# A decoder layer on one core: the starts and ends of all queues written out in an order of their own, output stage in 18 units

## The chip, the cores and the metric

The kernel runs on one core of a Trainium2 chip. The metric is the device time of one execution in microseconds, as the median of several runs. TensorE (PE in the profile) multiplies into PSUM, VectorE (DVE), ScalarE (ACT) and GpSimd (POOL) work element by element, and SyncE (SP) issues the DMAs. Each engine has a queue of its own that runs strictly in order; the queues meet only in semaphores.

## What is computed

x is 128 sequences x 64 tokens x 128 features in fp32, that is 8192 tokens. Three sublayers, each with a residual and a layer norm behind it:

```python
x = _layernorm(x + attn(x, ...))            # two heads of causal linear attention with exp features,
                                            # norm, then an MLP 128 -> 512 -> 128 with relu
x = _layernorm(x + retention(x, ctx, ctx))  # rotated q and k, decay mask, no softmax
x = _layernorm(x + ffn(x, ...))
# ffn:
def step(c, xt):                            # 128 steps, one per sequence, c is 64 x 128
    ft = sigmoid(xt @ wf.T + c @ uf.T + bf)
    it = sigmoid(xt @ wi.T + c @ ui.T + bi)
    gt = tanh(xt @ wc.T + c @ uc.T + bc)
    return ft * c + it * gt
h = tanh(einsum('tbi,oi->tbo', x, wo) + c_final @ uo.T + bo)
```

The recurrence runs along the axis of the 128 sequences, so its steps depend on each other one after the other, and the last layer's output needs the final state. No output row can therefore be finished before the last step.

## The kernel before, in words

**Tiling.** The tokens are cut into 32 blocks of 256 tokens (two tiles of 128), and each block holds four steps of the recurrence. Each engine has a function body(i) that calls small named functions, each for a block of its own age: in body(i) TensorE projects block i (project_vqk, project_z), attends and transposes for block i-1 (turn_features1, attention_scores, attend, turn_u), runs the MLP of i-2 (first_layer, second_layer), the retention of i-3 (keys, retained_values, turn_x1, queries, retention_scores), retention_output, turn_x2, the gates of x and step 0 of i-4, and steps 1 to 3 of i-5. So five to six blocks are in flight. The order inside body is written by hand and is the same for every i; a call whose block does not exist is left out by live(). The first bodies (0 to 5 on TensorE and VectorE, 0 to 6 on ScalarE, 0 to 4 on GpSimd) and the last (from 30, 31 or 29) are emitted from the same body outside of a loop; the middle is a hardware loop of three or four blocks per turn.

**A step of the recurrence.** TensorE adds the state's product to the candidate and to both gates (L367, six passes), ScalarE takes tanh of candidate, input gate and forget gate (L912, L917, L922 for step 0 and so on), and VectorE makes gain, the kept part and the new state (for step 1 L1164, L1169, L1179; for step 3 L1282, L1292, L1297), which the next step on TensorE waits for.

**Precision.** Large products are made of three passes over rounded parts (L361, L362, L363: low x high, high x low, high x high). The combined weights are therefore split into high and low parts at the start: ScalarE makes the high part, VectorE the low part. All preparation is tied to one place each: front_parts behind x_high(0) on ScalarE and ahead of everything on VectorE, late_parts behind keep_features1(0) and u_moments(0), and so on.

**Start.** SyncE loads seven matrices of 128 columns in one transfer, then xT of block 0, the constants (320 KB) and the other weights (1285 KB). TensorE makes, per head, the products with omega (L352, L353) and av x ao (L354), and waits for both halves of the split before its first projection.

**Output stage.** Behind the last step, the 64 tiles are taken in 16 groups of four: out = LN(x2 + tanh(x2 wo + state part)). TensorE makes tokens_part (L389, eight passes) and state_part (L722, two passes of 512 columns with the sum of bias and state product split in two), in four banks. ScalarE takes tanh (L1050). VectorE adds three tiles (L1491), GpSimd the fourth (L1695). VectorE makes statistics (L1515) and moments (L1497), GpSimd adds epsilon and takes the power -0.5 (L1700, L1702), VectorE makes the bias -mean x rstd (L1503) and scales one tile (L1508), ScalarE three (L1056). SyncE stores each group of 256 KB. ScalarE, VectorE and GpSimd loop over four groups per turn.

## Time and profile before

| | us |
|---|---|
| median of 3 runs | 569.39 (568.7 to 570.42) |
| the profiled execution | 570.55 |
| its span, first to last instruction | 568.8 |
| PE busy | 527.0 (93%) |
| DVE busy | 459.7 (81%) |
| ACT busy | 442.3 (78%) |
| POOL busy | 326.5 (57%) |

Busy times of different engines overlap, and a share of the whole span hides that start, middle, drain and output stage have different limits; the windows in the rows below cut the span by stage. Clock is the granted TensorE clock: 1.00 stands for 2.4 GHz, 0.50 for 1.2 GHz, and a value between them is the mean of a stretch with both. In a timeline, a line may hold several instructions (x2), and the bracket names what ended the engine's idle time.

### The profile page before, as it was taken

Reading aid. Unit: us, or ns where it says so; the run is one execution under the profiler, and the core shown is the slowest. Engines: PE = TensorE matmul, PEld = TensorE weight load, DVE = VectorE, ACT = ScalarE, POOL = GpSimd, SP = SyncE. Lnnn points to the kernel's source line nnn. Section 1 sums busy time; section 2 is a strip of 40 time slices with the busy share of each in tenths; the row PEclk is TensorE's granted clock in tenths of the full one; section 3 lists DMA queues with packets and bytes.
Section 4 is the critical chain, followed back from the end, with each engine's and each line's share of the span. In section 5 each row is a group of like instructions: output and inputs, shape, how many; then the busy total and the mean of one; then the engine's idle time right before and its main releaser. Section 6 shows DMA issues by size and latency. Waiting matters only on the chain.

```text
span 568.8 us, 13397 instructions
## 1 busy us (share of the span) xinstructions
PE 527.0 (93%) x4056; PEld 495.9 (87%) x4056; DVE 459.7 (81%) x1866; ACT 442.3 (78%) x1387; POOL 326.5 (57%) x568
## 2 busy tenths in 40 slices
PE   5699999999999999999999999999999999877860
PEld 4488999999999999999999999999999999767650
DVE  2568888888888888888888888888888888643796
ACT  3577888888888888888888888888888887732486
POOL 1236666656656566565556656665666656630685
PEclk9899999999999999999999999999999999977995
DMA  5102110111111111111111111001111100000133
GB/s 185 37 21 65 39 39 26 25 38 37 37 37 37 37 37 37 37 37 37 37 37 31 33 37 36 21 26 37 37 37 37 39 30 20 11 0 1 37 129 131
DMA packets 21196, 23.40 MB, mean 41 GB/s; under 512 B 2353, under 2 KB 18738, under 8 KB 21042
## 3 DMA queue, kind: packets, MB, share of 16 engines
q1 hardware_dynamic: 21170, 23.08, 13.4%
q8 instruction: 13, 0.21, 0.2%
q14 instruction: 13, 0.11, 0.1%
HBM read 18.88 MB, written 4.19 MB: 41 GB/s over the span
## 4 chain that ended last, share of the span: by engine, by line
PE 85%; DVE 4%; ACT 4%; POOL 4%; issue 2%; DMA 1%; POOLq 0%; DVEq 0%; ACTq 0%
PE gate_banks L367 14%; PE bank L361 8%; PE bank L362 8%; PE bank L363 8%; PE bank L615 5%; PE bank L573 4%; PE gate_banks L593 4%; PE banks L484 3%; PE banks L441 3%; PE bank L410 3%; PE bank L417 3%; PE banks L433 3%; PE banks L492 3%; PE bank L634 2%; PE banks L452 2%; PE bank L372 2%
## 5 line engine op out<-in xcount | busy, mean ns | idle before, releaser
L367 PE MATMUL gate_banks<-state,gate_u 128*128 128x64 f32 x768 | 103.0, 271 | 2.9 <-DVE state L1179 2.1
L367 PEld LDWEIGHTS gate_banks<-state,gate_u 128*128 128x128 f32 x768 | 98.4, 195 | 4.4 <-DVE state L1179 2.6
L1596 POOL TENSOR_TENSOR x_lo<-x1T,x_hi 128x256 fp32r<-128x256 f32 x32 | 23.5, 734 | 45.3 <-ACT x1T L825 45.3
L1139 DVE TENSOR_SCALAR x<-bank,mv,rstd 128x128 f32<-128x128 f32 x128 | 43.6, 401 | 2.0 <-POOL rstd L1585 2.0
L361 PE MATMUL bank<-sw_hi,x_lo 128*128 128x512 f32 x96 | 41.2, 429 | 1.6 <-issue 1.6
L1608 POOL TENSOR_TENSOR x_lo<-x2T_all,x_hi 128x256 fp32r<-128x256 f32 x32 | 23.5, 733 | 31.8 <-ACT x_hi L851 31.8
L1646 POOL TENSOR_TENSOR x_mlp_b<-x_mlp,wts 128x256 f32<-128x256 f32 x32 | 20.3, 634 | 35.5 <-DVE bank L1359 35.5
L361 PE MATMUL bank<-n_hi,sw_lo 128*128 128x256 f32 x128 | 38.7, 302 | 0.2 <-ACT hidden L799 0.2
L362 PE MATMUL bank<-sw_lo,x_hi 128*128 128x512 f32 x96 | 38.4, 400 | 0.0
L363 PE MATMUL bank<-sw_hi,x_hi 128*128 128x512 f32 x96 | 38.2, 398 | 0.0
L912 ACT ACTIVATE cand<-gate_banks,gate_b 128x64 f32<-128x64 f32 x32 | 10.0, 314 | 34.6 <-PE gate_banks L367 34.6
L363 PE MATMUL bank<-n_hi,sw_hi 128*128 128x256 f32 x128 | 35.8, 280 | 0.0
L362 PE MATMUL bank<-n_lo,sw_hi 128*128 128x256 f32 x128 | 35.7, 279 | 0.0
L615 PE MATMUL bank<-wts,hidden 128*128 128x128 f32 x256 | 35.4, 281 | 0.0
L799 ACT ACTIVATE hidden<-bank,b_beta 128x256 f32<-128x256 f32 x64 | 26.8, 470 | 9.2 <-PE bank L363 9.2
L573 PE MATMUL bank<-wts,hidden 128*128 128x128 f32 x256 | 33.8, 275 | 0.0
L1633 POOL TENSOR_TENSOR qT<-q_c,q_s 128x256 f32<-128x256 f32 x32 | 23.2, 725 | 16.6 <-DVE q_s L1320 16.6
L573 PEld LDWEIGHTS bank<-wts,hidden 128*128 128x128 f32 x256 | 31.3, 191 | 0.2
L615 PEld LDWEIGHTS bank<-wts,hidden 128*128 128x128 f32 x256 | 31.2, 192 | 0.0
L1127 DVE BATCH_NORM_STATS2 st<-bank 128x6 f32<-128x128 f32 x128 | 31.0, 284 | 0.1
L1563 POOL TENSOR_TENSOR x_lo<-xT,x_hi 128x256 fp32r<-128x256 f32 x32 | 23.3, 729 | 8.3 <-ACT x_hi L895 8.3
L840 ACT ACTIVATE hidden<-bank,b_beta 128x256 f32<-128x256 f32 x64 | 26.9, 472 | 1.5
(197 smaller groups left out, 1957.4 us busy)
## 6 DMA issues: line engine op xcount, KB each, us to landing
xT<-x_cols SPq DMA_DIRECT2D x32, 128.0 KB, 2.1
...
```

The source lines that it names most:

```text
L361: pe.matmul(dst, lhs_lo, rhs_hi, start=start, stop=False, skip_group_check=not start)
L362: pe.matmul(dst, lhs_hi, rhs_lo, start=False, stop=False, skip_group_check=not start)
L363: return pe.matmul(dst, lhs_hi, rhs_hi, start=False, stop=True, skip_group_check=not start)
L367: return pe.matmul(gate(g, k), gate_u[:, g, :], state[:], start=False, stop=True, skip_group_check=True)
L573: mm = pe.matmul(Y[:, t * P:(t + 1) * P], hidden[:, f, t * P:(t + 1) * P], w("w2")[:, f * P:(f + 1) * P], start=(f == 0 and t == 0), stop= ...
L615: mm = pe.matmul(Y[:, t * P:(t + 1) * P], hidden[:, f, t * P:(t + 1) * P], w("w2")[:, f * P:(f + 1) * P], start=(f == 0 and t == 0), stop= ...
L799: ins = act.activation(hidden[:, f, :], HID[f // 2][:, (f % 2) * BT:(f % 2 + 1) * BT], ACT.Relu, bias=b1[:, f:f + 1])
L840: ins = act.activation(hidden[:, f, :], HID[f // 2][:, (f % 2) * BT:(f % 2 + 1) * BT], ACT.Relu, bias=b1[:, f:f + 1])
L1127: ins = dve.bn_stats(st[n][:, t, :], src[t] if isinstance(src, list) else src[:, t, :])
L1139: ins = dve.tensor_scalar(dst[:, t, :], src[t] if isinstance(src, list) else src[:, t, :], mv[n][:, t, 0:1], rstd[n][:, t:t + 1], ALU.subt ...
L1596: pool.tensor_tensor(x1_lo[:], x1T[:], x1_hi[:].bitcast(F32), ALU.subtract).then_inc(x1lo_p, 1)
L1608: pool.tensor_tensor(x2_lo[:], x2T_all[:, bass.ds(b * BT, BT)], x2_hi[:].bitcast(F32), ALU.subtract).then_inc(x2lo_p, 1)
```

## The change

The functions stay as they are in what they compute, except for the output stage; what changes is where they are called.

1. **Loops shorter, ends written out.** TensorE and VectorE loop over blocks 6 to 26 (before: 6 to 29), ScalarE 7 to 27, GpSimd 5 to 25, SyncE 4 to 24, all but SyncE three blocks per turn. The order of calls inside the loop is the same as before. What lies ahead of and behind the loops is a written list of calls, with an order that differs from body's and that differs from block to block. The waits that protect a reused bank are written between the calls.
2. **More waits in the functions**, so that any order is safe: keys waits for clo_p, project_z0 for xlo_p, gates_of_x_lo for x2hi_a, second_layer1 for relu23_a, retention_output for rv_a, retention_scores for kT_p; on VectorE each cell_state waits for its cell_in, cell_in for the candidate's tanh, normalise_s1 for s2_v, normalise_s2 for x2all_p, and more of the kind; ScalarE and GpSimd have five or six each.
3. **Start.** The weights come as omega part (three matrices), xT(0), then the value part (four), constants, the rest. The preparation of weights is cut into small calls (omega_low1, value_w_low, rk_low, gate_w_low, ...) that stand at different places in the lists.
4. **Hand-over.** The last cell_state3 writes the state twice at once (state2), so the two copies go. The first output unit takes its state and bias directly (state_direct); the sum for the others (state_sum) comes behind it.
5. **Output stage in 18 units**: two of two tiles, 14 of four, two of two, all unrolled on every engine, with six banks and four buffers for tanh. VectorE adds all tiles of a unit and scales one tile in every second unit and in the last two; ScalarE scales the others. GpSimd makes no sum of a tile any more but, besides epsilon and power, -mean and the product -mean x rstd. A store follows each unit.

```diff
-W_COLS = [("aq_T", D), ("ak_T", D), ("av_T", D), ("ao", D), ("omega_T", M), ("aq", D), ("ak", D),
+W_COLS = [("aq_T", D), ("ak_T", D), ("omega_T", M), ("av_T", D), ("ao", D), ("aq", D), ("ak", D),
+UNITS = [(0, 2), (2, 2)] + [(t, GT) for t in range(GT, TILES - GT, GT)] + [(TILES - 4, 2), (TILES - 2, 2)]
+ON_DVE = [0, 1] + [n % 2 for n in range(len(UNITS) - 4)] + [1, 1]
...
         def _(pe):
...
-            for i in range(6):
-                body(i)
-            with pe.Fori(6, 27, 4) as i:
-                for n in range(4):
-                    body(i + n)
-            for i in range(30, NB + 5):
-                body(i)
+            omega_product1()
+            omega_product0()
+            value_product1()
+            value_product0()
+            project_z0(0)
+            project_vqk0(0)
+            project_vqk1(0)
+            project_z1(0)
+            pe.wait_ge(bias1_v, 1)
+            turn_features0(0)
+            project_vqk0(1)
+            turn_features1(0)
+            attention_scores0(0)
+            attention_scores1(0)
+            project_z0(1)
+            attend0(0)
+            attend1(0)
+            beta_part()
+            project_z1(1)
+            pe.wait_ge(u11_v, 1)
+            project_vqk1(1)
+            pe.wait_ge(bias1_v, 2)
+            turn_features0(1)
+            project_vqk0(2)
+            turn_u(0)
+            turn_features1(1)
+            project_z0(2)
+            attention_scores0(1)
+            attention_scores1(1)
+            first_layer0(0)
...
+            with pe.Fori(6, 25, 3) as i:
+                for n in range(3):
                     body(i + n)
...
+            step1_cand(28)
+            step1_gates(28)
+            pe.wait_ge(rw_v, 30)
+            keys(30)
+            retention_output(29)
+            first_layer0(31)
+            step2_cand(28)
+            step2_gates(28)
+            retained_values(30)
+            turn_x1(30)
+            step3_cand(28)
+            step3_gates(28)
...
+            gates_of_x_lo(30)
+            gates_of_x(30)
+            step0_cand(30)
+            step0_gates(30)
+            retention_scores(31)
+            retention_output(31)
+            step1_cand(30)
+            step1_gates(30)
...
+            step0_gates(31)
+            step1_cand(31)
+            step1_gates(31)
+            tokens1()
+            step2_cand(31)
+            step2_gates(31)
+            tokens0()
+            step3_cand(31)
+            step3_gates(31)
+            out_bias_row()
+            tokens2()
+            state_direct()
+            state_sum()
+            tokens4()
+            tokens3()
...
         def _(dve):
...
+            cell_state0(29)
+            decay_scores(30)
+            add_mlp(31)
+            s1_stats(31)
+            s1_moments(31)
+            cell_in1(29)
+            cell_keep1(29)
+            cell_state1(29)
+            add_retained(30)
+            s2_stats(30)
+            s2_moments(30)
+            normalise_s1(31)
+            cell_in2(29)
+            cell_keep2(29)
+            cell_state2(29)
+            normalise_s2(30)
...
+            for n in range(len(UNITS)):
+                residual(n)
+                if n >= 1:
+                    moments(n - 1)
+                if n >= 3:
+                    scaled(n - 3)
+                summed(n)
...
         def _(pool):
...
+                pool.wait_ge(f_mv, n + 1)
+                pool.tensor_tensor(e_ve[:, r], e_mv[:, r, 1], ln_eps[:, 1, 0:k], ALU.add).then_inc(f_ve, 1)
+                pool.tensor_tensor(e_nm[:, r], zeros[:, 0:k], e_mv[:, r, 0], ALU.subtract)
+                pool.wait_ge(f_ve, n + 1)
+                pool.tensor_tensor(e_rs[:, r], e_ve[:, r], minus_half[:, 0:k], ALU.pow).then_inc(f_rs, 1)
+                pool.wait_ge(f_rs, n + 1)
+                pool.tensor_tensor(e_nb[:, r], e_nm[:, r], e_rs[:, r], ALU.mult).then_inc(f_nb, 1)
```

## Rows read from the trace of the kernel before

**Rows 1.** Windows: length, busy PE, PEld, DVE, ACT, POOL (x count), clock, DMA share, GB/s.
```profile
8.20:36.20 28.00, 22.07 (x108) 17.57 (x109) 14.87 (x55) 15.07 (x46) 4.51 (x11) 0.94 0.16 49
36.20:79.20 43.00, 42.22 (x331) 39.51 (x329) 36.29 (x135) 35.58 (x110) 27.49 (x47) 1.00 0.13 38
...
109.20:394.60 285.40, 285.40 (x2302) 274.51 (x2301) 250.61 (x989) 242.00 (x780) 175.28 (x305) 1.00 0.12 35
...
469.70:482.35 12.65, 12.45 (x107) 11.97 (x107) 10.63 (x45) 8.71 (x28) 8.10 (x15) 1.00 0.08 22
482.35:493.30 10.95, 10.26 (x84) 9.60 (x84) 7.16 (x31) 7.82 (x26) 7.66 (x13) 1.00 0.06 14
493.30:504.90 11.60, 8.83 (x56) 7.93 (x55) 6.89 (x31) 5.98 (x20) 6.32 (x11) 0.85 0.00 0
504.90:518.05 13.15, 10.04 (x47) 9.07 (x48) 4.44 (x20) 4.21 (x14) 1.97 (x4) 0.61 0.00 0
518.05:524.20 6.15, 4.86 (x38) 4.21 (x36) 2.02 (x9) 2.67 (x9) 0.00 (x0) 1.00 0.01 3
524.20:568.80 44.60, 23.52 (x138) 18.54 (x138) 33.36 (x182) 28.26 (x64) 29.72 (x48) 0.81 0.26 95
```

**Rows 2.** Chain that ended last, 8 to 44 us: start us, us, what.
```profile
20.11 0.04 issue
...
34.30 0.23 PE bank L362
...
37.46 0.17 DVE z_bias L1332
```

**Rows 3.** Timeline of the start: start us, us, engine line op, idle before.
```profile
4.39 0.79 PE L352 MATMUL bank<-wts 64*128 64x128 f32 x2 [4.39 <-DMA wts<-weights]
...
8.24 0.76 PE L361 MATMUL bank<-sw_hi,x_lo 128*128 128x512 f32 x1 [1.61 <-issue]
...
21.07 0.48 PE L361 MATMUL bank<-sw_hi,x_lo 128*128 128x512 f32 x1
```

**Rows 4.** Timeline of TensorE in the drain.
```profile
507.63 1.54 PE L367 MATMUL gate_banks<-state,gate_u 128*128 128x64 f32 x6 [1.30 <-DVE state L1179]
...
510.40 1.54 PE L367 MATMUL gate_banks<-state,gate_u 128*128 128x64 f32 x6
...
520.06 0.88 PE L367 MATMUL gate_banks<-state,gate_u 128*128 128x64 f32 x6 [0.28 <-DVE state L1179]
...
522.17 0.88 PE L367 MATMUL gate_banks<-state,gate_u 128*128 128x64 f32 x6 [0.28 <-DVE state L1229]
```

**Rows 5.** Groups by line and shape, 534 to 558: xcount, busy us, mean ns, idle before.
```profile
L1056 ACT ACTIVATE x_all<-x_all,e_nb,e_rs x30 | 12.5, 482 | 0.0
L1702 POOL TENSOR_TENSOR e_rs<-e_ve,minus_half 128x4 f32<-128x4 f32 x12 | 12.5, 1039 | 0.9
L1515 DVE BATCH_NORM_STATS2 e_st<-x_all 128x6 f32 x39 | 8.4, 275 | 0.0
L1491 DVE TENSOR_TENSOR x_all<-x_all,e_h 128x384 f32 x10 | 5.9, 592 | 0.6 <-issue 0.3
...
L1497 DVE BATCH_NORM_AGGREGATE e_mv<-e_st 128x2 f32<-128x6 f32 x44 | 4.1, 154 | 0.0
...
L1700 POOL TENSOR_TENSOR e_ve<-e_mv,ln_eps 128x4 f32<-128x4 f32 x11 | 2.2, 202 | 2.9 <-DVE e_mv L1497 2.4
...
L1508 DVE TENSOR_SCALAR x_all<-x_all,e_mv,e_rs x9 | 2.9, 327 | 0.0
```

**Rows 6.** Timeline of the output stage.
```profile
527.96 1.19 ACT L1050 ACTIVATE e_h<-bank 128x512 f32<-128x512 f32 x2 [4.27 <-PE bank L722]
...
545.53 0.81 POOL L1695 TENSOR_TENSOR x_all<-x_all,e_h 128x128 f32 x1
...
547.67 0.46 POOL L1695 TENSOR_TENSOR x_all<-x_all,e_h 128x128 f32 x1
...
564.79 1.26 ACT L1056 ACTIVATE x_all<-x_all,e_nb,e_rs 128x128 f32<-128x128 f32 x3 [0.33 <-DVE e_nb L1503]
```

2523 lines of the change are left out of this document (1908 added, 615 removed).

## The prediction

> **What bounds the kernel now.** I read the stage windows first, because the change rebuilds both ends and leaves the middle in its old order. In the middle TensorE is busy for the whole stretch: 285.40 of 285.40 us, at granted clock 1.00, while VectorE is busy 250.6 and ScalarE 242.0 of it [rows 1]. A block takes 15.02 us there (19 blocks between 109.20 and 394.60), and nothing but TensorE work sets it. The ends differ. Before the loop lie 8.2 us until the first projection, 28.0 us in which TensorE is busy for 22.07 although it makes only 108 passes, and 43.0 us in which it is busy for 42.22 [rows 1]. After the last full block (469.70) come 12.65, 10.95, 11.60, 13.15 and 6.15 us, with ever fewer passes, and then 44.6 us of output stage in which TensorE is busy for 23.5 and VectorE for 33.4 [rows 1]. So the gains can lie only in three places: start, drain, output stage.
>
> **The loop (21 blocks instead of 24).** Same calls, same order, so the same TensorE passes: 15.02 us a block. What is new are waits. By my count of the two bodies TensorE gets six and loses one, VectorE gets 18, ScalarE 5, GpSimd 6. Each asks for something that the order already brings earlier (GpSimd's key product, ScalarE's rounded copy), so nobody behind them should be held by a late producer; what remains is the price of issuing a wait. It isn't in the trace by itself. From below it is nothing, since the present body has some 27 TensorE waits per block and still shows no idle time; from above I take the 0.04 us of issue between two dependent instructions in the chain [rows 2], 5 net waits x 0.04 x 21 = 4.2 us. I take 0: the busy row of 285.40 is nearest. VectorE's 18 waits would be 0.7 us, inside its 15.02 - 13.19 = 1.83 us of idle time per block. A gain is excluded, for the passes stay. The three blocks per turn in place of four on TensorE, ScalarE and GpSimd mean more jumps; VectorE already turns every three, and no idle time shows.
>
> **Start.** (a) The first weight load is cut from seven columns of matrices to three, with xT right behind it. The full load holds the first product until 4.39, and the first projection runs at 8.24, behind both heads' products, five ScalarE copies and five VectorE subtractions [rows 3]. The new order needs only the omega part: load at about 3.3 (an estimate from 192 of 448 KB, with 1.2 us that don't depend on the bytes; 4.39 at the most), products 0.9, two copies and two subtractions, each next to the other, 1.9, so z0(0) at 6.1, 2.1 us earlier. The value part follows in the 1.3 us of z0(0) at the low clock. (b) The 28-us stretch. Its 108 passes are 36 wide ones of the projections and 72 narrow ones. A wide one takes 0.23 once the clock is full (L362 at 34.30 [rows 2]); a block of the loop has 121 recorded passes, 12 of them wide, so a narrow one costs (15.02 - 12 x 0.235)/109 = 0.11 [rows 1]. The stretch holds 36 x 0.235 + 72 x 0.11 = 16.4 us of work: 11.6 us are lost, of which 5.93 is idle time and the rest low clock (0.76 us for the first wide pass) and stretched passes [rows 1, 3]. The cause is order: block 0's whole attention chain comes ahead of block 1's projection, which starts at 21.07 [rows 3], 12.8 us after block 0's. Between them lie 12 wide passes and 24 narrow ones, 5.5 us of work; the rest is waiting for ScalarE and VectorE. In the new order vqk0(1) and z0(1) stand between block 0's transposes and its attention, the preparation of late weights on VectorE is spread out, and z0(2) stands ahead of block 1's scores. Walked through with before's durations, the bias that releases turn_features0(2) comes at about 32.3, against 37.46 [rows 2]: 5.2 us earlier, the 2.1 of (a) within it; TensorE has then also done keys(0). The walk in short: z1(0) done at 11.2, bias 12.6, transposes until 14.6 around vqk0(1), scores until 15.8, z0(1), mask 16.7, attention 17.8, VectorE's heads until 19.6, vqk1(1) 19.7, bias(1) 22.5, transposes and vqk0(2), z0(2) until 25.2, scores 26.1, first layer, attention 27.9, z1(2) 30.9, bias(2) 32.3. (c) The last 43 us had 0.78 us of idle time, so nothing more is to be had there, and what is queued there is bound by TensorE. My walk took the full clock after about 11 us, while before's clock fell again between 15 and 20 for lack of work. I take 5.5 us for the start; bounds 3 (the low clock and one stall per block remain) and 7.5.
>
> **Drain.** Of the TensorE work after the last full block nothing is taken away, and the new list keeps the same pairing of blocks (step1(28) ahead of first_layer0(31), and so on), so the lag is the same. What can go is waiting inside. From 482.35 on the path is the recurrence: 15 steps and three times the gates of x. A step at the full clock has a period of 2.11 us (L367 at 520.06, next 522.17; its six passes take 0.88); at the low clock the passes take 1.54 and the period is 2.77 (507.63 to 510.40) [rows 4]. The stretches of 10.95, 11.60, 13.15 and 6.15 us make 41.85 [rows 1]. The floor is 15 x 2.11 + 3 x 1.1 = 35.0, at the full clock throughout and with nothing in between: 6.9 us to gain at the most. What I see taken away: cell_in1/keep1/state1 stand ahead of add_retained(29), (30) instead of behind it and half mixed with its statistics (0.4 to 0.7 us, twice); normalise_s2 goes behind cell 2 instead of ahead of it (0.3, twice); retention_output(31) stands ahead of step1(30) instead of behind it, so that add_retained(31) and its statistics run on VectorE while step 1 is on TensorE and ScalarE, where now the add waits for it with cell 1 queued behind (0.6); the eight token passes that stood between step0(31) and step1(31) move behind step 1 (0.25); the first drain stretch (12.65 for 11.8 of work) 0.4. Sum 3.0 to 3.6. The clock of 0.61 in the 13.15-us stretch [rows 1] costs up to 6 steps x 0.66 = 4.0, and a denser queue gives some of that back. I take 4.0. Below: 0, if the new order waits where the old one did not; 7 from above.
>
> **Output stage.** It lasts from the last state (524.2) to 568.8, 44.6 us [rows 1]. Costs per group of four tiles now: sum over 384 columns 0.59, four statistics 4 x 0.275, four moments 4 x 0.154, one scaled tile 0.33 on VectorE; three scaled tiles of 0.48 and a tanh on ScalarE; the small sum 0.20 and the power 1.04 on GpSimd [rows 5], beside one tile's sum of 0.46 to 0.81 [rows 6]. Consecutive instructions overlap by some 0.08. A group repeats every 2.14 us (the sum at 545.53 and the next at 547.67 [rows 6]), which is what GpSimd's sum, sum and power need in a row. The change: (a) GpSimd loses the tile's sum (-0.8 beside VectorE) and gets two small ones (+0.4) per unit: 0.3 + 1.05 + 0.25 = 1.6. (b) VectorE sums 512 columns (+0.13), loses the bias product (-0.12), and scales a tile in every second unit only: 0.60 + 0.29 + 0.80 + 0.14 = 1.83. (c) ScalarE scales 3 or 4 tiles at 0.39 from start to start: 0.49 + 1.4 = 1.9. (d) TensorE writes ahead into six banks rather than four; its 1.35 us per unit lies under that. (e) Begin: tanh starts 3.75 us after the last state now, at 527.96 [rows 6]. The new order has the first two tiles through tanh at about 1.2, but state_sum, tokens4 and tokens3 (0.43 and twice 1.7 at the low clock) stand ahead of the next, so tanh(1) comes at about 5.1. (f) End: three scaled tiles of 1.26 us [rows 6] become one of 0.48, the power has two columns and not four (-0.3), sum and statistics are half as long (-1.15). Now: 3.75 + 16 x 2.14 = 38.0, and the remaining 6.6 are the last group's own latency of 3.9 and the store's 2.7. New: 5.1, then 14 units x 1.9 and three half units x 1.0, 29.6, then 3.9 - 0.8 - 0.3 - 1.15 = 1.65, then 2.7: 39.1 us, 5.5 less. Bounds: 2, if ScalarE keeps idle time of 0.25 us per unit; 7.5 at the full clock in (e) (3.4 in place of 5.1).
>
> One rule speaks against this part. The row: a GpSimd sum of a tile takes 0.81 us when VectorE's own sum starts with it (545.53) and 0.46 alone (547.67) [rows 6]. That is also what "SBUF: two separate sides" of the page SBUF — State Buffer in the Trainium skill states: the port pair that both share is locked for a whole instruction, and a VectorE operation with two SBUF inputs blocks a GpSimd one. By it the wider VectorE sum would hold the new small GpSimd operations.
>
> **Sum.** 5.5 + 4.0 + 5.5 = 15.0 us off. The profiled execution has a span of 568.8 and took 570.55 us, so 555.5; the median of the runs is 569.39, 1.16 lower: **554.4 us**.
>
> **The rivals.** (A) GpSimd stays the bound of the output stage. Four dependent operations per unit, of which one waits for a sum of 0.6 us: 1.6 + 0.6 = 2.2, no better than the 2.14 now; the gain of that stage goes, about 560. For it: 0.81 against 0.46. Against it: the wait for the power's end falls, by my phases, into the last 0.15 us of the sum. (B) The written order stalls. It is fixed by someone's durations; where one is late, everything behind it in that queue waits, and start and drain give half: 559. For it: VectorE and ScalarE have only 12 and 15% left in full blocks. (C) The clock holds. If it is granted in full through drain and hand-over, five steps go from 2.77 to 2.11 and (e) costs 1.7 less: 4.9 us, 549.5. Against it: 0.61 and 0.85 in stretches whose idle share hardly changes. (D) Slower than before. VectorE's 18 new waits per block make it the bound of the loop: with 1.83 us of room it starts to bind at 0.10 us a wait, and eats all 15 us once a block is 0.71 longer, at (1.83 + 0.71)/18 = 0.14 us a wait; at 0.16 us, 573. The 0.04 of the chain speaks against it. (E) The written order moves nothing that was on the path: within 0.3% (1.7 us, about what a measurement of this kernel can tell from no change).
>
> **How the numbers follow.** Forecast 0.58 (550.5 to 558.5), A 0.12, B 0.12, C 0.13, D 0.03, E 0.02. Faster by over 0.3% are the first four: 0.95; same 0.02; slower 0.03. The range must reach A and C, their own spread added: 547.5 to 562.
>
> **What would show it.** Block period in the middle still 15.02 (else D). First projection near 6.1, tf0(2) near 32.5, loop entered near 73.7 instead of 79.2. The last state about 9.5 us earlier than 524.2; steps of 2.1 to 2.8. Output stage near 39 us, with VectorE and ScalarE both over 90% and GpSimd near 85%; a period of 2.1 would be A. The forecast is wrong if TensorE shows idle time between loop end and the last projection, or if the clock in the drain leaves 0.6.

## The result and the profile after

The changed kernel takes 564.6 us (median of 12 runs, 563.1 to 567.8) against 572.0 us for the kernel before (median of 12): ratio 0.987, 95% interval 0.984 to 0.990, some 7 us less. The forecast was 15 us less, and 564.6 lies 2.6 us above the range. Its profiled execution took 564.5 us with a span of 562.7, 6.1 less than the 568.8 before.

Windows by stage of the kernel after (columns as in [rows 1]); the cuts are the first projection, the third z_bias, the entry of the loop, its end, four states, the last state, and the end:

```profile
0.00:6.27 6.27, 1.95 (x12) 1.44 (x12) 1.34 (x10) 2.77 (x5) 0.92 (x5) 1.00 0.65 191
6.27:33.20 26.93, 22.75 (x127) 17.83 (x125) 16.39 (x57) 16.76 (x53) 5.19 (x9) 1.00 0.24 84
...
74.40:389.80 315.40, 315.40 (x2543) 303.20 (x2542) 276.99 (x1093) 268.06 (x864) 195.21 (x338) 1.00 0.12 35
389.80:464.50 74.70, 74.70 (x600) 71.65 (x599) 64.70 (x259) 61.39 (x203) 44.49 (x78) 1.00 0.12 35
464.50:476.73 12.23, 12.23 (x112) 12.23 (x111) 10.96 (x44) 9.31 (x31) 9.19 (x17) 1.00 0.08 24
476.73:487.90 11.17, 10.47 (x88) 9.87 (x87) 8.00 (x33) 8.19 (x26) 7.92 (x14) 1.00 0.05 13
487.90:499.97 12.07, 9.74 (x62) 8.55 (x61) 7.44 (x30) 6.04 (x20) 6.05 (x10) 0.86 0.00 0
499.97:512.64 12.67, 8.30 (x39) 7.17 (x37) 4.51 (x19) 4.22 (x14) 2.32 (x5) 0.58 0.00 1
512.64:522.19 9.55, 8.93 (x33) 7.42 (x34) 2.33 (x10) 2.67 (x9) 0.00 (x0) 0.50 0.01 2
522.19:562.70 40.51, 23.43 (x157) 21.29 (x156) 30.55 (x159) 29.39 (x72) 27.61 (x72) 0.79 0.28 104
```

Read beside [rows 1]: in the loop TensorE is busy for 315.40 of 315.40 us, 15.02 us for each of 21 blocks as before, and for all of the 74.7 us behind it, so the new waits cost nothing. The last row is 40.5 us and was 44.6. What is out of line stands between: the granted clock of the last stretch of steps is 0.50, the lower of its two levels (1.2 GHz, where 1.00 is 2.4 GHz), and it was 1.00 before. Two marks serve for all that follows: the write of the state behind step 0 of block 28 ("state0(28)") and the end of the last state.

| us | before | after | gained | forecast |
|---|---|---|---|---|
| start, to state0(28) | 481.68 | 476.73 | 4.95 | 5.5 |
| drain, state0(28) to the last state | 42.54 | 45.46 | -2.9 | 4.0 |
| output stage, from there to the end | 44.6 | 40.5 | 4.1 | 5.5 |

The start keeps its promise in this pair of profiles, the output stage gives three quarters, and the drain, forecast at 4.0 us faster, is 2.9 slower. Here is the drain's end. Timeline of TensorE, kernel after, block 31 (start us, us, engine line, operation, tiles, count, idle time before it and what ended it):

```profile
512.92 1.54 PE L400 MATMUL gate_banks<-state,gate_u 128*128 128x64 f32 x6 [1.29 <-DVE state L2229]
514.26 1.17 PE L412 MATMUL bank<-wts,x2T_all 128*128 128x128 f32 x4
515.76 1.54 PE L400 MATMUL gate_banks<-state,gate_u 128*128 128x64 f32 x6 [0.34 <-DVE state L2040]
517.10 1.17 PE L412 MATMUL bank<-wts,x2T_all 128*128 128x128 f32 x4
518.20 1.22 PE L460 MATMUL bank<-bo_row,ones_row 1*128 1x256 f32 x2
519.34 1.54 PE L400 MATMUL gate_banks<-state,gate_u 128*128 128x64 f32 x6
520.82 0.79 PE L481 MATMUL bank<-bo_row,ones_row 1*128 1x128 f32 x2
521.54 1.86 PE L412 MATMUL banks<-wts,x2T_all 128*128 128x128 f32 x7
```

The six passes of a step (L400) take 1.54 us here and took 0.88 at 520.06 and 522.17 before [rows 4]. The bias row of tokens0 (L460, until 519.42) stands in front of step 3, whose state was ready at 518.56, and out_bias_row with tokens2 (L481, L412) stands in front of state_direct, which begins at 523.41 although the state was complete at 522.19.

### The profile page after: what moved, and what is told of

Its sections match the earlier page's. It is cut to its first block, busy times and chain, and to the rows that moved or that the text cites. A ratio compares the mean times of both kernels' runs of the same rounds, so it can differ in the third digit from the quotient of the medians.

```text
span 562.7 us, 13848 instructions
## 1 busy us (share of the span) xinstructions
PE 528.7 (94%) x4062; PEld 498.3 (89%) x4062; DVE 459.2 (82%) x1845; ACT 442.3 (79%) x1395; POOL 325.4 (58%) x592
## 4 chain that ended last, share of the span: by engine, by line
PE 84%; DVE 7%; ACT 4%; POOL 3%; issue 2%; DMA 1%; SPq 0%; DVEq 0%; POOLq 0%
PE gate_banks L400 14%; PE bank L394 8%; PE bank L395 7%; PE bank L396 7%; PE bank L679 5%; PE bank L643 5%; PE gate_banks L660 4%; PE banks L569 3%; PE bank L698 3%; PE banks L689 3%; PE bank L507 2%; PE banks L536 2%; PE banks L576 2%; PE bank L515 2%; PE banks L543 2%; PE banks L528 2%
## 5 line engine op out<-in xcount | busy, mean ns | idle before, releaser
L400 PE MATMUL gate_banks<-state,gate_u 128*128 128x64 f32 x768 | 105.6, 275 | 4.4 <-DVE state L2040 2.1
L400 PEld LDWEIGHTS gate_banks<-state,gate_u 128*128 128x128 f32 x768 | 100.9, 199 | 7.3 <-DVE state L2040 2.7
```

Of the source, the lines that this page charges most:

```text
L400: return pe.matmul(gate(g, k), gate_u[:, g, :], state[:], start=False, stop=True, skip_group_check=True)
```

## The experiments

A theory and its rival. **M**: the drain lost because the change spread its late token passes (tokens0 to tokens4 and the bias rows) differently. The eight passes that stood behind step 0 of block 31 are gone from there, TensorE has less in its queue, and the clock stays at half. **Q**: what costs is what stands in front of what in the queues; the clock is not at stake.

Kernels with "before" in the name change the kernel before, all others the kernel after. The table gives, from each profile, state0(28), the drain, the output stage and the mean granted clock of the whole, and from all runs the ratio to the runs of the kernel before that were made beside it, with its 95% interval. The intervals are 0.6 to 1.0% wide and neighbours overlap; where they do, as for a1 and the kernel after, the ratios do not tell two kernels apart, and what is said rests on the states in the traces. One note on words: the expectations speak of "dummy passes", and each such call of 128 columns is two passes in the trace, as is one tile of a token unit (x4 for two tiles, x8 for four).

| kernel | state0(28) | drain | output | clock | ratio |
|---|---|---|---|---|---|
| before | 481.68 | 42.54 | 44.6 | 0.970 | 1 |
| after | 476.73 | 45.46 | 40.5 | 0.964 | 0.987 (0.984 to 0.990) |
| a1 tokens behind step 0 | 477.83 | 42.85 | 39.7 | 0.973 | 0.983 (0.979 to 0.988) |
| a2 no tokens in steps | 478.45 | 45.63 | 45.1 | 0.955 | 0.996 (0.993 to 0.999) |
| a3 before, no tokens in steps | 484.40 | 46.08 | 48.0 | 0.951 | 1.011 (1.006 to 1.016) |
| b2 dummy passes | 478.08 | 39.97 | 39.9 | 0.982 | 0.977 (0.973 to 0.982) |
| a4 decay behind cell 0 | 477.33 | 47.37 | 41.1 | 0.959 | 0.992 (0.989 to 0.995) |
| b1 dense | 478.47 | 39.63 | 37.5 | 0.985 | 0.978 (0.974 to 0.982) |
| b3 dense, own order | 477.94 | 38.96 | 37.5 | 0.988 | 0.974 (0.969 to 0.978) |
| b4 useful passes only | 479.42 | 44.72 | 37.5 | 0.966 | 0.974 (0.970 to 0.978) |
| b5 dense from block 29 | 477.75 | 39.86 | 37.5 | 0.987 | 0.973 (0.969 to 0.977) |
| b6 the same, behind step 3 | 478.90 | 39.88 | 37.5 | 0.985 | 0.976 (0.973 to 0.979) |
| p2 before, dense | 483.64 | 43.20 | 44.5 | 0.968 | 1.000 (0.997 to 1.003) |
| p3 before, dense from 29 | 480.14 | 41.22 | 43.5 | 0.987 | 0.994 (0.992 to 0.997) |
| p4 before, filled like b5 | 480.31 | 38.89 | 44.2 | 0.986 | 0.992 (0.989 to 0.995) |
| c1 one front load | 477.71 | 43.65 | 39.8 | 0.970 | 0.991 (0.988 to 0.994) |
| c2 value products later | 478.37 | 45.47 | 40.5 | 0.964 | 0.988 (0.984 to 0.993) |
| h1 tokens2 behind the state | 478.71 | 47.04 | 40.9 | 0.955 | 0.989 (0.984 to 0.993) |
| o1 one more GpSimd operation | 478.04 | 45.56 | 42.0 | 0.963 | 0.990 (0.985 to 0.994) |
| o2 last unit whole | 479.07 | 47.10 | 40.7 | 0.955 | 0.990 (0.985 to 0.994) |

### Is it the clock? a1, a2, a3, b2

**a1** puts one token unit back where eight passes had stood.

```diff
             step0_gates(31)
+            tokens2()
             step1_cand(31)
...
             out_bias_row()
-            tokens2()
             state_direct()
```

> Tests why the drain gave back 3 us. Edit: of the kernel after, one unit of the late token work (tokens2, eight TensorE passes) moves from behind out_bias_row to between step0_gates(31) and step1_cand(31), where the kernel before had eight such passes. Theory M (the last steps are slow because TensorE has too little in its queue and runs at granted clock 0.50): the step's six passes go back from 1.54 us to 0.88 in at least the last two steps, the states of block 31 come 2.1 to 2.3 us apart instead of 2.85, state_direct no longer stands behind 2 us of tokens2; 2 to 3 us faster than the kernel after. Rival Q (the clock falls by itself, what costs is what stands in front in the queues): eight passes in front of step 1 delay it by 0.4 us or nothing, steps stay at 2.85, and only the 1 to 1.4 us in front of state_direct goes; about 1 us faster or none.

Timeline of TensorE in a1, block 31:

```profile
512.61 1.55 PE L412 MATMUL banks<-wts,x2T_all 128*128 128x128 f32 x8
514.12 0.88 PE L400 MATMUL gate_banks<-state,gate_u 128*128 128x64 f32 x6
...
516.31 0.88 PE L400 MATMUL gate_banks<-state,gate_u 128*128 128x64 f32 x6 [0.80 <-DVE state L2040]
...
517.62 0.69 PE L460 MATMUL bank<-bo_row,ones_row 1*128 1x256 f32 x2
518.49 0.88 PE L400 MATMUL gate_banks<-state,gate_u 128*128 128x64 f32 x6 [0.18 <-DVE state L2094]
```

The steps take 0.88 us again and the states come 2.19, 2.18 and 2.18 us apart instead of 2.84, 2.85 and 3.57; the bias row, still in front of step 3, is short enough at the full clock to delay nothing. The drain is 2.6 us shorter; the ratio is 0.4% lower (2.3 us), with intervals that overlap. M, in all three steps. By windows of 1 us the clock rose at 513.5 us in a1, 0.9 us into the eight passes, and in the kernel before at 517.8, 1.4 us into them (they begin at 516.42). In both they follow the gates of x of block 31 without idle time, so what is shown is that the busy stretch with them brought the clock back and the one without them (kernel after, idle from 511.6 to 512.92) did not.

**a2** goes the other way: all token passes and bias rows of block 31 behind its last state. **a3** does that to the kernel before.

```diff
             step1_gates(31)
-            tokens1()
             step2_cand(31)
             step2_gates(31)
-            tokens0()
...
             step3_gates(31)
-            out_bias_row()
-            tokens2()
+            pe.wait_ge(state3_v, NB)
+            tokens0()
             state_direct()
+            out_bias_row()
             state_sum()
+            tokens1()
+            tokens2()
             tokens4()
```

> The other end of the same question. Edit: of the kernel after, every token pass and bias row that stands between the steps of block 31 moves behind its last state, so that nothing stands in front of a step. Theory M: the steps stay at the half clock, 2.8 us apart, step 3 without the bias row in front of it at 2.85 instead of 3.57, so the last state comes only 0.7 us earlier, and the output stage starts later because its inputs are still to be made: same as the kernel after or up to 2 us slower. Rival Q: with the queue free the steps go to 2.1 us, the last state comes 3 us earlier, and the whole is 1 to 2 us faster.

```diff
                 gate_matmul(1, 1).then_inc(gates1_mm, 1)
-                if last_block(b):
-                    tokens_part(1)
...
-                    tokens_part(2)
...
-                    tokens_part(0)
...
-            tokens_part(3)
+            for g in range(4):
+                tokens_part(g)
```

> The cause put into the kernel before. Edit: of the kernel before, the three token parts that stand inside the steps of its last block move behind the state's product. Theory M: its last steps, now 2.1 us apart at granted clock 1.00, fall to the half clock and 2.8 us apart, so the last state comes 1.5 to 2 us later; and the output stage gets its inputs later too, 1 to 2 us; 2 to 4 us slower than the kernel before. Rival Q: the steps keep 2.1 us or get 0.2 us faster, and only the output stage's part of the loss is seen, 1 to 2 us.

Timeline of TensorE in a3, the last two steps of the kernel before without passes between them:

```profile
524.98 1.54 PE L367 MATMUL gate_banks<-state,gate_u 128*128 128x64 f32 x6 [1.23 <-DVE state L1174]
527.75 1.54 PE L367 MATMUL gate_banks<-state,gate_u 128*128 128x64 f32 x6 [1.23 <-DVE state L1224]
```

In a2 nothing stands in front of a step, and the steps are still 2.84 us apart; only step 3 gains the 0.7 us of the bias row. It is 5 us slower than the kernel after rather than the 0 to 2 that I had allowed, since its output stage, whose first units now wait for their passes at the half clock, is 4.6 longer. In a3 the kernel before takes on the after's fault: 2.77 us a step for 2.11, 1.1% slower in all (6 us, where 2 to 4 were expected). Not all of that is the edit's: in this profile the clock is at 0.50 from 501.6 us on, ahead of the first place where the two kernels differ, and what the edit shows is that it stays there. The expectation of Q fails in both.

**b2** leaves order and queues and adds only passes that compute nothing used.

```diff
+            def filler(k):
+                for t in range(k):
+                    pe.matmul(bank[5][:, t * D:(t + 1) * D], x2T_all[:, t * P:(t + 1) * P], w("wo"), start=True, stop=True)
...
             step1_gates(30)
+            filler(4)
...
             step2_gates(30)
+            filler(4)
...
             step3_gates(30)
+            filler(4)
...
             step0_gates(31)
+            filler(4)
```

> The clock by itself. Edit: the kernel after with four dummy passes (128 columns each, into a bank whose content is no longer needed) behind step 1, 2 and 3 of block 30 and step 0 of block 31; they compute nothing that is used, and order and waits stay. Theory M: TensorE has more in its queue, the granted clock from 500 us on rises from 0.50 to 0.57 to over 0.8, the steps go from 2.85 to 2.1 to 2.3 us, 2 to 4 us faster than the kernel after. Rival Q: added passes only delay what stands behind them, 4 x 0.2 to 0.4 us, so 0 to 1.5 us slower.

Timeline of TensorE in b2, block 30 (L754 are the added passes):

```profile
504.55 1.11 PE L754 MATMUL banks<-wts,x2T_all 128*128 128x128 f32 x8
...
506.01 0.88 PE L400 MATMUL gate_banks<-state,gate_u 128*128 128x64 f32 x6
```

More work makes it faster: 1% under the kernel after (5.8 us by the ratios), drain 40.0 for 45.5 us. States of blocks 30 and 31 come 2.18 us apart, and the stretch of the gates of x of block 31 takes 3.29 for 4.82. M had 2 to 4 us; it is more, for the same passes also shorten those gates. As order and waits are untouched, what b2 gains is the granted clock, and the clock goes by what is in TensorE's queue. All 20 profiles agree on block 31: in the nine kernels with nothing behind its step 0, the steps behind it come 2.77 to 2.85 us apart (3.57 or 3.58 with the bias row in front); in the eleven with eight passes or more there, 2.10 to 2.38.

### The order of the drain: a4, b1, b3, b4 and the kernel before with fill

**a4** undoes two moves of the change in block 30.

```diff
-            decay_scores(31)
             cell_in0(30)
             cell_keep0(30)
             cell_state0(30)
+            decay_scores(31)
...
-            retention_output(31)
             step1_cand(30)
             step1_gates(30)
+            retention_output(31)
```

> Tests the second stretch of the drain. Edit: of the kernel after, VectorE's decay_scores(31) moves behind cell_state0(30), and TensorE's retention_output(31) behind step1_gates(30), as in the kernel before. My theory: step 3 of 29 to step 0 of 30 takes 5.30 us in the kernel after against 4.46 before because cell 0 waits on VectorE behind decay_scores(31), which waits for scores made at the half clock; with this edit it is back at 4.5, step 1 of 30 loses up to 0.5 of what it had gained, net 0.3 to 0.8 us faster than the kernel after. Rival (the stretch is longer for the lower clock alone): 5.3 stays, no gain, or 0.3 us slower because retention_output now delays add_retained.

This missed. From step 3 of 29 to step 0 of 30 it takes 4.95 us for 5.30, so being ahead of decay_scores is worth 0.35; but step 0 to step 1 takes 4.42 for 2.18, because retention_output(31) (L515, 1.17 us at the half clock) now ends at 503.0, and add_retained(31), its statistics and then cell 1 follow in VectorE's queue, until 504.66. I had priced that at 0.5. The drain is 1.9 us longer than the kernel after's; the ratios (0.992 and 0.987) have intervals that touch.

**b1** takes all suspects away at once; **b3** is b1 without a4's two moves, so in the change's own order.

```diff
             step1_gates(30)
+            tokens4()
             step2_cand(30)
             step2_gates(30)
+            tokens3()
             turn_x2(31)
             step3_cand(30)
             step3_gates(30)
+            tokens2()
...
             step0_gates(31)
+            tokens1()
+            tokens0()
             step1_cand(31)
             step1_gates(31)
-            tokens1()
+            filler(4)
             step2_cand(31)
             step2_gates(31)
-            tokens0()
+            filler(4)
             step3_cand(31)
             step3_gates(31)
+            filler(2)
             out_bias_row()
-            tokens2()
             state_direct()
             state_sum()
-            tokens4()
-            tokens3()
```

> All suspected causes taken away at once. Edit: the kernel after with the edit of the kernel with decay_scores behind cell 0, its five late token units spread as fill behind step 1, 2, 3 of block 30 and behind step 0 of block 31, four, four and two dummy passes behind step 1, 2, 3 of block 31, and then the bias row and the state's product with nothing else in front. Theory M: steps 2.1 to 2.3 us apart at granted clock near 1.00 from 500 us on (10 steps x 0.5 to 0.7 us), the hand-over to the output stage 2 us earlier: 6 to 9 us faster than the kernel after, near 556. Rival Q (the clock falls whatever is in the queue): the passes only stand in front of steps, drain as long or 1 to 2 us longer, 1 to 2 us gained at the hand-over, so within 1 us of the kernel after.

> Is the order that the change wrote for block 30 the better one once the clock is full? Edit: as the dense drain (same token units and dummy passes), but decay_scores(31) stays ahead of cell 0 of block 30 and retention_output(31) ahead of step 1 of block 30, as in the kernel after. My theory: at granted clock 1.00 the scores are there sooner, so decay_scores costs cell 0 at most 0.5 us, while step 1 of 30 comes back from 3.30 to 2.2; 0.5 us faster to 0.3 us slower than the dense drain with the old order, and 6 to 7 us faster than the kernel after. Rival (the written order of this block is a loss at any clock): 0.8 us slower than the dense drain.

Both came as M had them, granted clock 1.00 from the mark to the last state. The states of b3 in blocks 30 and 31 are 2.18 to 2.38 us apart (4.14 and 3.30 into their steps 0), its drain is 39.0 us. Between b1 and b3: 3.60 against 4.14 us into step 0 of 30, 3.30 against 2.18 into step 1, so at the full clock these two moves of the change gain 0.6 us together.

**b4** asks how far useful passes alone go.

```diff
             step1_gates(30)
+            tokens4()
...
             step0_gates(31)
+            tokens3()
...
             step1_gates(31)
-            tokens1()
+            tokens2()
...
             step2_gates(31)
+            tokens1()
             tokens0()
...
             out_bias_row()
-            tokens2()
             state_direct()
             state_sum()
-            tokens4()
-            tokens3()
```

> No dummy passes: edit: of the kernel after, the five late token units alone are placed as fill: tokens4 behind step 1 of block 30, tokens3, tokens2 and tokens1 with tokens0 behind steps 0, 1 and 2 of block 31, then bias row and the state's product. Theory M: block 31 runs at 2.2 us a step from its second step on as with eight passes behind step 0, and the hand-over has a full clock and no passes in front: 3.5 to 5 us faster than the kernel after; block 30 keeps most of its half clock. Rival (eight passes between two steps are longer than the gap at the half clock, 1.7 us): the steps come 2.8 us or more apart, only the hand-over's 1.5 to 2 us is gained.

Six of its eight runs lie at 555.3 to 556.6 us of span and two at 561.2 and 561.6; the profiled one is of the latter, its clock fell at the end of block 29 and was 0.50 through block 30, and even so the states of block 31 are 2.17 to 2.38 apart. By the ratio it is as fast as b3, without a dummy pass, 3 us more than I had hoped.

That leaves the question what the written order is worth by itself. The kernel before had to be seen at the full clock too. **p2**: the dummy passes, eight calls behind steps 1, 2 and 3 of block 30. **p3**: also two and four behind steps 2 and 3 of block 29.

```diff
             def step1_gates(b):
                 gate_matmul(0, 1)
                 gate_matmul(1, 1).then_inc(gates1_mm, 1)
+                if isinstance(b, int) and b == NB - 2:
+                    filler(4)
+                    filler(4)
...
             def step2_gates(b):
...
+                if isinstance(b, int) and b == NB - 3:
+                    filler(2)
+                if isinstance(b, int) and b == NB - 2:
+                    filler(4)
+                    filler(4)
...
```

> The order of before at the full clock. Edit: the kernel before with eight dummy passes behind steps 1, 2 and 3 of block 30, nothing else. If the loss in the drain is the granted clock alone (theory M), the kernel before gains from the same fill: its steps of block 30 go from 2.75 to 2.1 to 2.3 us and the gates of x of block 31 from 4.68 to 3.3, 2.5 to 3.5 us faster than the kernel before, near 566 to 567. And the order written by the change would be worth what its drain (39.0 us from state0(28) to the last state in the dense kernel with its own order) is shorter than this one's: 2 to 3 us by the terms of my prediction, since those terms were counted at the full clock; by the rival (the written order is worth nothing or less) this one's drain is 39 us too.

> The two orders at one clock. Edit: the kernel before with eight dummy passes behind steps 1, 2 and 3 of block 30, and two and four behind steps 2 and 3 of block 29. Its granted clock should stay at 1.00 from 480 us on and its runs lie within 1 us of each other. If the written order of the drain is worth the 3.0 to 3.6 us of my prediction, this drain takes 42 to 42.6 us from state0(28) to the end of the last state, against 39.9 in the dense kernel with the change's order and the same early passes (39.0 without them): 1.5 to 3 us more. If the order is worth nothing (the rival, which the lowest runs of the dense kernel before speak for: 566.5 us), it takes 39 to 40 us, and the span is near 566.5, 4 to 5 us faster than the kernel before by the clock alone.

Neither answered. p2's clock fell in step 3 of block 29, ahead of the first of its passes (0.88 in the 11 us ahead of block 30), and it gained nothing. p3 kept 1.00, but its fill stands in its own way. Timeline of TensorE in p3, block 30:

```profile
503.04 2.00 PE L400 MATMUL banks<-wts,x2T_all 128*128 128x128 f32 x16
...
504.88 0.61 PE L425 MATMUL bank<-rv_tok,ret_w 128*128 128x128 f32 x4
```

The eight calls are 16 passes, 2.00 us, and retention_output(31) (L425), on which add_retained and cell 1 wait, is queued behind them: 4.50 us into step 1 of 30. **p4** has four calls for eight in block 30 and puts the first four behind retention_output(31). With the passes that the kernel before has in block 31 anyway, this is the fill of b5 up to the last step; b5 (below) is b3 with two and four calls more in block 29.

```diff
             def retention_output(b):
...
                 mm.then_inc(rout_mm, 1)
+                if isinstance(b, int) and b == NB - 1:
+                    filler(4)
...
             def step2_gates(b):
...
+                if isinstance(b, int) and b == NB - 3:
+                    filler(2)
+                if isinstance(b, int) and b == NB - 2:
+                    filler(4)
...
```

> The two orders at one clock and with equal fill. Edit: the kernel before with four dummy calls (eight passes) behind retention_output(31), step 2 and step 3 of block 30, and two and four calls behind steps 2 and 3 of block 29. If the order that the change writes is worth what I predicted (3.0 to 3.6 us), the drain from state0(28) to the end of the last state takes 42 to 43 us, against 39.86 in the dense kernel after with the same early fill. If it is worth nothing, it takes 39 to 40 us. From the pieces of the last run I now expect 39.2 to 39.8, a span near 563, 5 us under the kernel before in its fastest runs, by the clock and nothing else.

Windows of p4 (the order of before), then of b5 (the order of after), state0(28) to the end of the last state, both cut near the ends of blocks:

```profile
480.31:489.00 8.69, 7.99 (x65) 7.37 (x65) 6.20 (x28) 6.93 (x23) 5.98 (x11) 1.00 0.05 16
489.00:499.03 10.03, 8.70 (x75) 8.27 (x73) 6.43 (x28) 6.07 (x20) 6.34 (x12) 1.00 0.01 2
499.03:509.50 10.47, 9.24 (x69) 7.90 (x68) 5.56 (x23) 4.11 (x14) 3.63 (x7) 1.00 0.01 2
509.50:519.20 9.70, 7.83 (x60) 7.00 (x59) 2.94 (x13) 3.56 (x12) 0.00 (x0) 1.00 0.00 0
```

```profile
477.75:485.20 7.45, 6.91 (x58) 6.42 (x57) 5.72 (x25) 6.31 (x21) 5.10 (x10) 1.00 0.06 18
485.20:496.61 11.41, 10.02 (x82) 9.15 (x80) 7.45 (x31) 6.85 (x24) 7.36 (x13) 1.00 0.01 1
496.61:507.29 10.68, 9.06 (x67) 7.99 (x67) 6.03 (x24) 4.32 (x15) 3.77 (x7) 1.00 0.01 3
507.29:517.61 10.32, 8.86 (x65) 7.75 (x65) 3.02 (x13) 3.56 (x12) 0.00 (x0) 1.00 0.00 0
```

38.89 and 39.86 us, all at 1.00; b3, without fill in block 29, takes 38.96. So the order written by the change is worth nothing in the drain. Against b3 it gains 2.0 us at some steps (2.18 for 2.70 into step 1 of 30) and gives 2.0 back at others (4.14 for 3.17 into step 0 of 30). At equal fill it is 1.0 us the longer, and 0.9 of that is one step, 3 of 29: with passes behind it, it takes 3.30 us in b5 and 2.40 without them in b3, while in p4's order the same passes cost it nothing (2.33). And 3.7 us of the kernel before's own drain (42.54) were the clock as well.

### How steady: b5 and b6

The spans of b3 run from 553.4 to 558.9. **b5** adds passes to b3 one block earlier, **b6** only those behind step 3.

```diff
             step2_gates(29)
+            filler(2)
...
             step3_gates(29)
+            filler(4)
```

> Edit: the dense drain with the change's own order, with two more dummy passes behind step 2 and four behind step 3 of block 29. In that kernel and others the granted clock was seen to fall as early as 497 us in some runs (spans from 553.5 to 559 in one kernel). If that is what spreads the runs, this one has its highest run within 2 us of its lowest, and a median 0 to 1.5 us lower; if the added passes only delay step 3 and the gates of x, it is 0.3 us slower with the same spread.

> Candidate for the fastest version. Edit: the dense drain with the change's own order and four more dummy calls behind step 3 of block 29, none behind step 2. Theory M: the clock stays at 1.00 to the end of the drain in every run (spans within 1 us), and step 3 of block 29 keeps its 2.4 us, so the drain takes 39.0 us and the span is 554.0 to 554.6, 0.5 to 0.9 us under the version with both. If the clock falls ahead of step 3 of block 29 in some runs, these lie at 557 to 559.

b5's six spans lie between 554.8 and 555.5 us, and it has the lowest median of all, by 0.2 us: 557.0 us, ratio 0.973, 1.4% under the kernel after. The spans of b3 go with their mean clock (553.4 to 555.6 us at 0.984 to 0.988, 557.5 at 0.978, 558.9 at 0.974), so its spread was the clock. That it fell a block early in the slower runs is inferred: only one run of each kernel has a trace. The price is step 3 of 29, whose state comes 3.30 us behind the last instead of 2.40, and b6, meant to save that, has the same 3.30. Timeline of b6 shows why:

```profile
495.22 0.31 ACT L1373 ACTIVATE cand<-gate_banks,gate_b 128x64 f32<-128x64 f32 x1
...
495.46 1.11 PE L754 MATMUL bank<-wts,x2T_all 128*128 128x128 f32 x8
...
496.41 0.38 PE L405 MATMUL bank<-con,x 128*128 128x128 f32 x2
...
496.83 0.38 ACT L1363 ACTIVATE x2T_all<-bank 128x256 f32<-128x256 f32 x1 [0.88 <-PE bank L405]
...
497.11 0.28 ACT L1383 ACTIVATE gate_banks<-gate_banks,gate_b 128x64 f32<-128x64 f32 x1
```

The fill (L754) is behind step 3 but ahead of turn_x2(30) (L405), and ScalarE's copy of the turned tile (L1363) stands in its queue ahead of the forget gate's tanh (L1383) of the very step that TensorE had finished. In b3 that tanh ran at 495.23, 0.98 us behind the step's first tanh; here it is 1.89 behind it. Not tried: the fill behind turn_x2.

### The start: c1, c2

```diff
-                sp.dma_start(wts[:, 0:OMEGA_COLS], weights[:, 0:OMEGA_COLS]).then_inc(omega_in, 16)
+                sp.dma_start(wts[:, 0:FRONT_COLS], weights[:, 0:FRONT_COLS]).then_inc(omega_in, 16)
...
```

> Tests term (a) of the start. Edit: of the kernel after, the front weights (six columns of matrices) come in one load instead of two, so the first product waits for all of them. My theory: the first product starts near 4.1 us instead of 3.35, the first projection near 7.0 instead of 6.27, and all behind it is 0.7 us later: 0.5 to 1.0 us slower than the kernel after. Rival (the start is bound by what lies behind, the order of projections, not by the load): the 0.7 us is gone by the time the loop is entered, no change.

The first product comes at 4.38 instead of 3.35 us, the first projection at 6.86 instead of 6.27. But 6.27 is the kernel after's best: in 12 other profiles with the split load it came between 6.53 and 7.26, because value_product1 stands in front of it and waits for the second part. Timeline of a1's start:

```profile
6.18 0.58 PE L448 MATMUL banks<-wts 64*128 64x128 f32 x1 [1.62 <-DMA wts<-weights]
...
6.91 0.79 PE L394 MATMUL bank<-sw_hi,x_lo 128*128 128x512 f32 x1
```

**c2** moves both value products behind project_z0(0).

```diff
             omega_product0()
-            value_product1()
-            value_product0()
             project_z0(0)
+            value_product1()
+            value_product0()
```

> The start once more. With the split load the first projection has come between 6.27 and 7.10 us in six profiles, against 6.86 in the run with one load, because value_product1 stands in front of it in TensorE's queue and waits for the second load. Edit: of the kernel after, both value products move behind project_z0(0). My theory: the first projection then needs the omega part alone and comes at 5.8 to 5.9 us whatever the second load does, and the loop is entered 0.5 to 1.1 us earlier; about 0.7 us faster than the kernel after. Rival (what lies behind, project_vqk0 and z1 with the value parts, waits for the same load): the first projection is early, the third block's bias is not, no change.

The first projection starts at 5.73, but the next (vqk0(0), which needs the value parts) at 9.17 instead of 7.72, and the loop is entered no earlier than in the others. The rival was right. Neither kernel is told apart from the kernel after to better than about 2 us: the clock's spread in the drain covers it (c1's spans run from 561.2 to 565.9). In sum the split load is worth next to nothing: the first part is there 1.0 us sooner, but the second only at 5.55 to 6.53 us, later than the whole single load (4.38), and the first projection waits for it. The gain over 8.24 us comes from the shorter list ahead of the first projection, which in c1 follows the first product by 2.48 us and in the kernel before by 3.85.

### The output stage: h1, o1, o2

```diff
             out_bias_row()
-            tokens2()
             state_direct()
             state_sum()
+            tokens2()
             tokens4()
```

> The hand-over alone. Edit: of the kernel after, tokens2 (eight passes, 2.08 us at the half clock) moves from in front of state_direct to behind state_sum. My theory: state_direct starts 0.2 to 0.4 us after the last state instead of 1.2, the first tanh at +1.3 to 1.5 instead of +2.3; but the second unit then waits for the same passes, behind the state's sum, so its tanh stays near +5.3, and the whole is 0 to 0.5 us faster than the kernel after. Rival (the first unit's chain through GpSimd sets the ramp): 1 us faster.

The first tanh moves from 2.3 to 1.3 us behind the last state, the second from 5.3 to 5.6, and the stage takes 40.9 for 40.5: no gain, as held. In the dense kernels, with the clock at 1.00 and those units made earlier, the second tanh comes at 2.3 and the stage takes 37.5.

```diff
                 pool.tensor_tensor(e_nm[:, r], zeros[:, 0:k], e_mv[:, r, 0], ALU.subtract)
+                pool.tensor_tensor(e_nb[:, r], zeros[:, 0:k], e_mv[:, r, 0], ALU.subtract)
```

> Tests rival A of the prediction, that GpSimd sets the output stage. Edit: of the kernel after, GpSimd makes one more small subtraction per unit (into a tile that is written again behind it). If VectorE and ScalarE are the bound, as I hold, the period of two units stays at 3.65 us and the time within 0.5 us of the kernel after. If GpSimd's chain of one unit is the bound, each unit is 0.13 to 0.77 us longer: 2.5 us slower or more.

GpSimd in the middle of the stage, kernel after, then o1:

```profile
543.38 0.20 POOL L3130 TENSOR_TENSOR e_ve<-e_mv,ln_eps 128x4 f32<-128x4 f32 x1 [0.30 <-DVE e_mv L2802]
...
545.14 0.21 POOL L3130 TENSOR_TENSOR e_ve<-e_mv,ln_eps 128x4 f32<-128x4 f32 x1 [0.17 <-DVE e_mv L2802]
...
547.04 0.20 POOL L3130 TENSOR_TENSOR e_ve<-e_mv,ln_eps 128x4 f32<-128x4 f32 x1 [0.30 <-DVE e_mv L2802]
```

```profile
543.46 0.21 POOL L3130 TENSOR_TENSOR e_ve<-e_mv,ln_eps 128x4 f32<-128x4 f32 x1
...
547.11 0.21 POOL L3130 TENSOR_TENSOR e_ve<-e_mv,ln_eps 128x4 f32<-128x4 f32 x1
```

3.66 us for two units and 3.65 with the added operation, which fills GpSimd's idle time: it does not set the row. But the stage is 1.5 us longer, outside the 0.5 that I allowed and short of the 2.5 of the rival: counted from the second tanh, the ninth unit's e_ve comes 0.5 us later (16.4 for 15.9), the six units behind it take 10.95 us in both, and the last three, two of them half units, take 0.8 more. So GpSimd sets the ramp and the end. Ramp of the kernel after:

```profile
530.26 0.77 POOL L3130 TENSOR_TENSOR e_ve<-e_mv,ln_eps 128x2 f32<-128x2 f32 x1
530.31 0.67 DVE L2787 TENSOR_TENSOR x_all<-x_all,e_h 128x512 f32<-128x512 f32 x1
...
530.35 0.88 ACT L1890 ACTIVATE x_all<-x_all,e_nb,e_rs 128x128 f32<-128x128 f32 x2 [1.29 <-POOL e_nb L3135]
...
531.91 0.76 POOL L3135 TENSOR_TENSOR e_nb<-e_nm,e_rs 128x2 f32<-128x2 f32 x1
531.95 0.67 DVE L2787 TENSOR_TENSOR x_all<-x_all,e_h 128x512 f32<-128x512 f32 x1
...
532.71 0.49 ACT L1890 ACTIVATE x_all<-x_all,e_nb,e_rs 128x128 f32<-128x128 f32 x1 [1.00 <-POOL e_nb L3135]
```

A small GpSimd operation that takes 0.20 us takes 0.77 where it meets a sum of VectorE. The Trainium skill (page SBUF — State Buffer, section "SBUF: two separate sides") has the two engines share a port, and the trace agrees here; it costs in the ramp, where the small operations fall into the sums, and not in the row shown above.

```diff
-UNITS = [(0, 2), (2, 2)] + [(t, GT) for t in range(GT, TILES - GT, GT)] + [(TILES - 4, 2), (TILES - 2, 2)]
-ON_DVE = [0, 1] + [n % 2 for n in range(len(UNITS) - 4)] + [1, 1]
+UNITS = [(0, 2), (2, 2)] + [(t, GT) for t in range(GT, TILES - GT, GT)] + [(TILES - 4, 4)]
+ON_DVE = [0, 1] + [n % 2 for n in range(len(UNITS) - 3)] + [1]
```

> Term (f), the end. Edit: of the kernel after, the last four tiles are one unit and not two, so 17 units; one of its tiles is scaled on VectorE. By the prediction's terms the last unit's sum, statistics and moments take 0.3 + 0.55 + 0.3 us more, its power 0.3 more and its scaling two tiles more (0.8), against one half unit fewer in the row (1.0): 1.2 to 1.6 us slower than the kernel after from last-state end to the end of the span. Rival (the end is set by the store's 2.7 us, which is the same): no change.

From the second tanh to the end it takes 35.55 us against 35.20: halving the last unit is worth 0.35, not the 1.2 to 1.6 of my terms.

## Why the prediction was wrong

**What bounds the kernel, and the loop: right.** 15.02 us a block, no idle time of TensorE; the 18 VectorE waits were free. Rival D is out.

**Start, forecast 5.5: 4.95 between the two profiles, in this pair the order part right.** First projection 6.27 (forecast 6.1), third z_bias 32.99 (32.3), loop entered 4.75 us earlier. But the two profiles flatter it: state0(28) is at 476.73 in the kernel after and at 477.3 to 479.4 in the 14 other profiles of its kind, and at 480.1 to 484.4 in the five with the old start. By the medians (478.1 and 481.7) it is worth 3.6 us. And part of that is the clock again. It fell once, near 24 us, in six of the 15 profiles with the new start, which are the six latest (478.45 to 479.42), and near 16 us, once or twice, in three of the five with the old one (481.68 to 484.40). Where it did not fall, the new start is at 476.7 to 478.4 and the old at 480.1 and 480.3: 2.4 us by the medians, under the lower bound of 3 that I gave. Of (a), the part that rested on the split load was wrong: I had the value part land "in the 1.3 us of z0(0)", and did not ask where value_product1 waits for it, which is in front of z0(0) in the same queue.

**Drain, forecast 4.0, measured -2.9: this is the step that failed**: 6.9 of the 8.9 us by which the two profiles miss the forecast. It failed three times over.

First, "Sum 3.0 to 3.6" of what the order takes away (its own terms add up to 2.65 to 3.25). I listed each wait that the new order shortens and none that it makes longer. Set at one clock, the order of before takes 38.89 us and the new one 38.96 (b3) or, at equal fill, 39.86 (b5). The gains are there one by one (step 1 of 30 comes 0.52 us sooner), 2.0 us in all; as much is lost, the largest piece being 0.97 into step 0 of 30. Of that, 0.54 is decay_scores(31) ahead of cell 0 (4.14 in b3, 3.60 in b1, which puts it behind), a move of which I said nothing; the other 0.43 no run traces to a move.

Second, "the eight token passes that stood between step0(31) and step1(31) move behind step 1 (0.25)". I counted these passes as something in the way, and gave 0.25 us for their going. They were what brought the clock up for the last three steps: putting eight back gives 2.6 us of drain (a1), taking them from the kernel before costs its steps 0.66 each (a3).

Third, "a denser queue gives some of that back", and "Below: 0". The new queue isn't denser: from about state0(30) to state0(31) it has 39 passes in 12.67 us, where the kernel before had 47 in 13.15 [rows 1]. I took the half clock of [rows 1] as a state of that stretch and not as an outcome of what is queued in it, and then had no case in which it is worse. The lower end of the range held no loss, and so the range ended at 562 where the median is 564.6. One of the prediction's own signs, "if the clock in the drain leaves 0.6", did come, but downwards: 0.58 there, 0.50 in block 31.

At the half clock the bias row in front of step 3 comes due as well (0.7 us, a2), which is free at the full one (a1). The 1.2 us that out_bias_row and tokens2 hold back state_direct fall into the output stage; taking tokens2 away from there (h1) did not shorten it.

**Output stage, forecast 5.5, measured 4.1: the mechanism right, one term mis-sized.** The second tanh at 5.3 us (forecast 5.1), the row at 1.83 us a unit (forecast 1.9, both engines full as described), so the row is 1 us better than forecast. From the second tanh to the end it is 35.2 us in place of 34.0: ramp and end together are 2.2 us longer than my terms. In (f), halving the last unit is worth 0.35 (o2), for at the end GpSimd works without a pause, and a half unit costs it 1.23 us (e_ve at 557.43 and 558.66) and not the 1.0 that I took, a whole one 1.54 (from 555.89); and the ramp, for which I had no term, has ScalarE idle for 1.29 and 1.00 us on GpSimd.

**The rivals.** A: the collision is real, but it and GpSimd's own pace count in the ramp and at the end; in the row GpSimd does not set the unit. B, as far as stalls go: waits behind tokens0, tokens2 and decay_scores exist, and at the full clock they eat what the order gains (2.0 us against 2.0, b3 and p4). C named the right quantity with the wrong sign: "if it is granted in full" is what b3 and b5 made of it, 8 us below the kernel after where I had 5, since the gates of x and the hand-over (37.5 for 40.5) gain as well. At one clock and equal fill the rebuilt kernel is 8.3 us ahead of the old one (b5 555.1, p4 563.4 us of span): 2.6 in the start, -1.0 in the drain, 6.7 in the output stage, though b5 also makes its output units earlier than the change does. D's 573 should read 576 by its own terms (0.16 x 18 - 1.83 = 1.05 us a block, 21 blocks, less the 15.0).

Profiles and medians agree on the total, though not on its parts. The medians of the start (3.6) and the output stage's 4.1 make 7.7 us, and 7.4 are measured between the medians of all runs; so over many runs the drain's loss is smaller than the 2.9 us of the two profiles, since the kernel before loses its clock too in its slower runs. That is a remainder, not a measurement, and the output stage in it is from one pair of profiles. By it the 7.6 us missing from the forecast are some 4 in the drain, 2 in the start and 1.4 in the output stage.
